# Bias rows as products, scores in four quadrants, values in column tiles, and one exponential over eight heads, in a two-layer attention and feed-forward kernel

**Trace summary.** One profiled execution on the slowest core, in us unless ns is written; L12 is line 12 of the kernel. 1 busy time (PEld: TensorE's weight loads), 2 busy tenths in 40 slices (PEclk: granted clock), 3 DMA queues, 4 the chain that ended last, 5 costly groups with the idle time before them and its releaser, 6 DMA issues.

```text
span 1303.8 us, 36624 instructions
## 1 busy us (share of the span) xinstructions
PE 1173.4 (90%) x12884; PEld 868.2 (67%) x12884; DVE 1123.0 (86%) x3503; ACT 1000.3 (77%) x3586; POOL 731.3 (56%) x404
## 2 busy tenths in 40 slices
PE   4789999999999999999999999999999999999976
PEld 3566766766766676676676667667667676766652
DVE  4588998998889899889889989988988998998873
ACT  2478878788788888878878887787887888887762
POOL 2556556655655655665565565566556556556530
PEclk9899999999999999999999999999999999999996
DMA  3000000000000000000000000000000000000000
GB/s 85 16 8 18 10 17 16 8 16 16 8 16 16 12 12 16 16 8 16 16 10 14 16 16 9 16 16 8 16 16 8 16 16 14 10 16 14 8 6 7
DMA packets 45100, 19.73 MB, mean 15 GB/s; under 512 B 9541, under 2 KB 44679, under 8 KB 45066
## 3 DMA queue, kind: packets, MB, share of 16 engines
q1 hardware_dynamic: 44202, 19.03, 5.3%
q10 hardware_dynamic: 864, 0.26, 0.1%
HBM read 15.08 MB, written 4.19 MB: 15 GB/s over the span
## 4 chain that ended last, share of the span: by engine, by line
PE 50%; ACT 33%; DVE 7%; issue 5%; POOL 3%; SPq 0%; DMA 0%; DVEq 0%; POOLq 0%
PE bank L599 39%; ACT c_E L474 15%; PE bank L602 11%; ACT b_E L458 8%; ACT d_XP L383 3%; ACT b_PT L383 2%; POOL ln_r L330 2%; ACT b_O L383 1%; ACT b_xn L510 1%; DVE ln_mv L934 1%; ACT c_OT L383 1%; DVE b_cmp L970 1%; DVE ln_n L946 0%; DVE bank L1088 0%; DVE b_cmp L971 0%
## 5 line engine op out<-in xcount | busy, mean ns | idle before, releaser
L352 POOL TENSOR_TENSOR z_P<-b_O,b_cf 128x2560 f32<-128x2560 f32 x64 | 290.8, 4543 | 25.1 <-DVE b_cf L1027 25.1
L344 POOL TENSOR_TENSOR b_VP<-b_wv,b_GX 128x2560 f32<-128x2560 f32 x64 | 286.7, 4479 | 31.7 <-DVE b_wv L987 31.7
L336 POOL TENSOR_TENSOR a_xb<-xin,a_bv 128x128 f32<-128x128 f32 x64 | 29.1, 455 | 393.9 <-DVE x L962 393.9
L474 ACT ACTIVATE c_E<-bank,c_max 128x64 f32<-128x64 f32 x1024 | 233.6, 419 | 0.6 <-DVE c_max L998 0.6
L599 PE MATMUL bank<-W1K,d_XP 128*128 128x512 f32 x384 | 185.6, 620 | 0.0
L383 ACT ACTIVATE b_O<-bank 128x260 f32<-128x260 f32 x128 | 42.6, 384 | 135.0 <-PE bank L599 135.0
L599 PEld LDWEIGHTS bank<-W1K,d_XP 128*128 128x128 f32 x384 | 69.1, 193 | 78.1 <-issue 78.1
L458 ACT ACTIVATE b_E<-bank,b_max 128x64 f32<-128x64 f32 x512 | 116.7, 417 | 1.4 <-DVE b_max L993 1.2
L330 POOL TENSOR_TENSOR ln_r<-ln_v,halfneg 128x3 f32<-128x3 f32 x68 | 59.0, 868 | 83.9 <-DVE ln_v L941 80.0
L1005 DVE TENSOR_TENSOR z<-z_P 128x1280 f32<-128x1280 f32 x64 | 102.8, 1606 | 0.3 <-POOL z_P L352 0.3
L998 DVE TENSOR_REDUCE c_max<-bank 128x8 f32<-128x512 f32 x128 | 87.3, 684 | 10.6 <-PE bank L599 10.6
(11 more groups left out here) (172 smaller groups left out, 3394.5 us busy)
## 6 DMA issues: line engine op xcount, KB each, us to landing
cin<-ctx_dram SPq DMA_DIRECT2D x128, 64.0 KB, 1.9
xin<-x_dram SPq DMA_DIRECT2D x64, 64.0 KB, 1.8
out_dram<-y SPq DMA_DIRECT2D x64, 64.0 KB, 1.6
mrow<-mask_dram SPq DMA_DIRECT2D x64, 4.1 KB
m_wk<-m_wk_dram SPq DMA_DIRECT2D x1, 256.0 KB, 2.9
m_wq<-m_wq_dram SPq DMA_DIRECT2D x1, 256.0 KB, 3.1
w1raw<-w_dram SPq DMA_DIRECT2D x1, 256.0 KB
w2raw<-w_dram SPq DMA_DIRECT2D x1, 256.0 KB
```

Source lines behind the costliest of these rows:

```text
L344: sig(nc.gpsimd.tensor_tensor(b_VP[:, :, :, :], g, v, ALU.mult), "b_VP")
L352: sig(nc.gpsimd.tensor_tensor(z_P[:, :, :, :], a, c, ALU.mult), "z_ZP")
L474: last = nc.scalar.activation(c_E[:, h, g % J4, g // J4, :], bk[:, g * SEQ:(g + 1) * SEQ], ACT.Exp, bias=c_max[:, h, g:g + 1])
```

**Starting point.**

- median of 3 runs: 1305.44 us (1304.34 to 1305.7)
- the profiled execution: 1305.55 us, span 1303.8 us
- TensorE matmul, busy: 1173.4 us (90%), 12884 instructions
- VectorE, busy: 1123.0 us (86%), 3503 instructions
- ScalarE, busy: 1000.3 us (77%), 3586 instructions
- GpSimd, busy: 731.3 us (56%), 404 instructions
- chain that ended last, by engine: PE 50%, ACT 33%, DVE 7%, issue 5%, POOL 3%
- transpose of c_ON, one tile (two instructions): 0.33 us each, mean
- transpose of the context for block c, one instruction: 0.27 us, mean
- copy of the transposed output, c_OT: 0.28 us
- mask of the ranks, b_mask: 0.20 us

**Computes.**

```python
x = x + a(_layernorm(x))   # one-head cross attention to ctx_1024, with biases bq, bk, bv
x = x + b(_layernorm(x))   # 8 heads of 64; values and outputs gated by the top 2 of 5 experts
x = x + c(_layernorm(x))   # 16-head cross attention (heads of 8) to ctx_1024, masked, Wo, bo
x = x + d(_layernorm(x))   # quantised linear 128->512, 3-tap conv over tokens, silu, linear 512->128

# b
scores = einsum('bhid,bhjd->bhij', q * scale, k); probs = softmax(scores)
attn = einsum('bhij,bhjd->bihd', probs, v)
# c
scores = where(mask, einsum('bnlh,bnph->bnlp', qm, km) / sqrt(8), -1e8)
out = einsum('bnlp,bnph->bnlh', softmax(scores), vm)          # 16 heads of 8
out = out.transpose(0, 2, 1, 3).reshape(B, L, 128) @ Wo.T + bo
```

**Change tried.** It does these things.

- The biases of block a's values and of block c's output are no longer added by GpSimd to the residual. Each is a bfloat16 product of a matrix whose first three rows are ones with a bias split into three parts, accumulated into the same PSUM region. The residual x of block a is loaded a second time by DMA. The constant operands with 2 or 3 rows are padded to 128.
- Block b's scores go to two PSUM banks and to all four quadrants of TensorE in turn. VectorE adds the negated maxima to the scores in PSUM (b_shift), and ScalarE takes one exponential over 512 columns.
- The gate mask (b_mask) is folded into the instructions that use it. ScalarE makes tanh + 1 in an instruction of its own (b_tanh1).
- Block c's transposed context isn't transposed again: block a's copy of it is kept and handed on by two DMA transfers inside SBUF.
- Block c's values are multiplied as stationary column tiles of 32, with the transposed probabilities moving, so that the output comes out transposed. The sums come from products with ones, spread over the same rows. The transpose of the output (c_turno) and its copy (c_ot) go.
- The lists of all engines are written anew.

```diff
-        bank = [... psum_tensor(f"bank{i}", [P, 512], F32) for i in range(8)]
-        bA, b0, b1, b2, c0, c1, d0, d1 = bank
+        bank = [... psum_tensor(f"bank{i}", [P, 512], F32) for i in range(6)]
+        bA, b2, c0, c1, d0, d1 = bank
+        b01 = ctx.enter_context(nc.psum_tensor("bank_b01", [P, 1024], F32))
+        b0, b1 = b01[:, 0:512], b01[:, 512:1024]
...
# SyncE
-            def load1(t, i):
-                edge(sp, "c_T", t - 1)
-                sp.dma_start(cin1[i][:, :], ctx_rows[bass.ds(t * TOK, TOK), :]).then_inc(c_in[i], 16)
...
+            def load2(t, i):
+                need(sp, "a_x1", t - 1)
+                sp.dma_start(xres[i][:, :], x_rows[bass.ds(t * TOK, TOK), :]).then_inc(r_in[i], 16)
+            def keep(t, i):
+                need(sp, "a_XT", t + 1)
+                earlier_dma(sp, ct_in, t, i, 2)
+                sp.dma_start(ctxT[i][:, :], a_XT[:, 1, :]).then_inc(t_in[i], 16)
+            def hand(t, i):
+                sp.wait_ge(t_in[i], one_dma(t, i))
+                edge(sp, "c_qkv", t - 1)
+                sp.dma_start(c_CT[i][:, :], ctxT[i][:, :]).then_inc(ct_in[i], 16)
...
# GpSimd
-            def a_bias(t, i):
-                sig(nc.gpsimd.tensor_tensor(a_xb[:, :], xin[i][:, :], a_bv[:, :], ALU.add), "a_xb")
-            def c_bias_add(t, i):
-                sig(nc.gpsimd.tensor_tensor(c_xb[:, :], x2[i][:, :], c_bias[:, :], ALU.add), "c_xb")
...
# ScalarE
+            def b_tanh1(t, i):
+                need(act, "b_th", t + 1)
+                sig(nc.scalar.activation(b_t1[:, :], b_th[:, :], ACT.Copy, bias=1.0), "b_t1")
...
             def b_exp(t, i):
-                need(act, "b_max", t + 1)
-                for g in range(8):
-                    last = nc.scalar.activation(b_E[:, g * SEQ:(g + 1) * SEQ], b0[:, g * SEQ:(g + 1) * SEQ], ACT.Exp,
-                                                bias=b_max[:, g:g + 1])
-                sig(last, "b_E")
+                need(act, "b_sh", t + 1)
+                shifted = b01[:, :].rearrange("p (a x) -> p a x", a=2)[:, :, 0:256]
+                sig(nc.scalar.activation(b_E[:, :].rearrange("p (a x) -> p a x", a=2), shifted, ACT.Exp), "b_E")
...
-            def c_ot(t, i):
-                need(act, "c_OT", t + 1)
-                copy(c_OT[:, :], c1[:, 0:P], "c_OTs")
...
# TensorE
             def c_turn(t, i):
-                turn(c0[:, 0:P], c_xn[:, :])
-                sig(turn(c0[:, P:2 * P], cin1[i][:, :]), "c_T")
+                sig(turn(c0[:, 0:P], c_xn[:, :]), "c_T")
...
             def a_proj(t, i):
-                sig(mm(bA[:, 2 * P:3 * P], a_XT[:, 1, :], a_wv[:, :]), "a_qkv")
+                mm(bA[:, 2 * P:3 * P], a_XT[:, 1, :], a_wv[:, :], True, False)
+                sig(mm(bA[:, 2 * P:3 * P], ones3[:, :], AB[:, :], False, True), "a_qkv")
...
-                mm(d1[:, :], onesb[0:3, :], CB[:, :], True, False)
+                mm(d1[:, :], ones3[:, :], CB[:, :], True, False)
...
             def b_scores(t, i):
-                for j in range(J0):
+                for j in range(J0 // 2):
                     for b in range(2):
                         toks = slice(b * SEQ, (b + 1) * SEQ)
-                        for hh in range(2):
-                            rows = slice(64 * hh, 64 * hh + 64)
-                            last = mm(b0[rows, (2 * j + b) * SEQ:(2 * j + b + 1) * SEQ],
-                                      b_Q[rows, j, toks], b_K[rows, j, toks])
+                        at = slice((2 * j + b) * SEQ, (2 * j + b + 1) * SEQ)
+                        for half, bk in enumerate((b0, b1)):
+                            for hh in range(2):
+                                rows, out = slice(64 * hh, 64 * hh + 64), slice(64 * (hh ^ half), 64 * (hh ^ half) + 64)
+                                jj = j + half * (J0 // 2)
+                                last = mm(bk[out, at], b_Q[rows, jj, toks], b_K[rows, jj, toks])
...
             def c_values(t, i):
-                for g in range(J1):
+                for m in range(2):
                     for s in range(2):
-                        rows = slice(64 * s, 64 * s + 64)
-                        last = mm(c0[rows, g * 2 * VW:(g + 1) * 2 * VW], c_PT[:, g, rows],
-                                  c_V[:, J4 * (2 * s + g // J4) + g % J4, :, :].rearrange("p b d -> p (b d)"))
+                        for k in range(4):
+                            mm(c0[32 * k:32 * k + 32, m * SEQ:(m + 1) * SEQ], c_V[:, k + 4 * m, 32 * s:32 * s + 32],
+                               c_PT[:, 2 * k + s, m * SEQ:(m + 1) * SEQ], s == 0, s == 1)
+                for s in range(2):
+                    for k in range(4):
+                        last = mm(c0[32 * k:32 * k + 32, P:2 * P], c_ones[:, s, :], c_PT[:, 2 * k + s, :], s == 0, s == 1)
                 sig(last, "c_O")
...
-            def c_turno(t, i):
-                need(pe, "c_n", t + 1)
-                sig(turn(c1[:, 0:P], c_ON[:, :, :, :].rearrange("p b j d -> p (b j d)")), "c_OT")
-
             def c_down(t, i):
-                need(pe, "c_OTs", t + 1)
-                for b in range(2):
-                    rows = slice(64 * b, 64 * b + 64)
-                    for s in range(2):
-                        last = mm(c0[rows, 0:P], c_OT[rows, s * SEQ:(s + 1) * SEQ], c_wo[rows, s, :], s == 0, s == 1)
+                need(pe, "c_n", t + 1)
+                mm(c0[:, 0:P], ones3[:, :], OB[:, :], True, False)
+                for m in range(2):
+                    for b in range(2):
+                        rows = slice(64 * b, 64 * b + 64)
+                        last = mm(c0[rows, 0:P], c_OT[:, m * SEQ:(m + 1) * SEQ], c_wo[:, m, b, :], False, m == 1)
                 sig(last, "c_out")
...
# VectorE
-                sig(v.scalar_tensor_tensor(x1[i][:, :], bA[:, 2 * P:3 * P], a_small[:, 2:3], a_xb[:, :],
+                sig(v.scalar_tensor_tensor(x1[i][:, :], bA[:, 2 * P:3 * P], a_small[:, 2:3], xres[i][:, :],
                                            ALU.mult, ALU.add), "a_x1")
...
-            def b_masks(t, i):
-                sig(v.tensor_scalar(b_mask[:, :], b_rank[:, :], 1.5, None, ALU.is_lt), "b_mask")
...
+            def b_shift(t, i):
+                need(dve, "b_max", t + 1)
+                m = b_max[:, :].rearrange("p (a g) -> p a g", a=2).unsqueeze(3).broadcast_to([P, 2, 4, SEQ])
+                sig(v.tensor_tensor(b_groups, b_groups, m, ALU.add), "b_sh")
...
             def c_recips(t, i):
-                sig(v.reciprocal(c_r[:, :, :].unsqueeze(3), c_out[:, :, :, HD:VW]), "c_r")
+                sig(v.reciprocal(c_r[:, :], c0[:, P:2 * P]), "c_r")
             def c_normalise(t, i):
-                sig(v.tensor_tensor(c_ON[:, :, :, :].rearrange("p b j d -> p j b d"), c_out[:, :, :, 0:HD],
-                                    c_r[:, :, :].unsqueeze(3).broadcast_to([P, J1, 2, HD]), ALU.mult), "c_n")
+                sig(v.tensor_tensor(c_OT[:, :], c0[:, 0:P], c_r[:, :], ALU.mult), "c_n")
```

More of the change, by code:

```diff
@@ L17 @@
 LN_EPS = 1e-5
+FILLS_FIRST, FILLS = 9, 22
 H0, DH, E = 8, 64, 5
@@ L78, in sem @@
             return ctx.enter_context(nc.semaphore(name))
-        bank = [ctx.enter_context(nc.psum_tensor(f"bank{i}", [P, 512], F32)) for i in range(8)]
-        bA, b0, b1, b2, c0, c1, d0, d1 = bank
+        bank = [ctx.enter_context(nc.psum_tensor(f"bank{i}", [P, 512], F32)) for i in range(6)]
+        bA, b2, c0, c1, d0, d1 = bank
+        b01 = ctx.enter_context(nc.psum_tensor("bank_b01", [P, 1024], F32))
+        b0, b1 = b01[:, 0:512], b01[:, 512:1024]
         ident = sb("ident", [P, P])
@@ L110, in moe_transformer @@
         W2T = sb("W2T", [P, HC, P], BF16)
[L111 to L114, removed]
+        bias3 = sb("bias3", [3, HID + P])
+        ab_h, ab_h2, ab_nr = sb("ab_h", [3, P], BF16), sb("ab_h2", [3, P], BF16), sb("ab_nr", [3, P])
+        cb_h, cb_h2 = sb("cb_h", [3, HID + P], BF16), sb("cb_h2", [3, HID + P], BF16)
+        cb_nr, cb_low = sb("cb_nr", [3, HID + P]), sb("cb_low", [3, 1])
+        CB = sb("CB", [P, HID], BF16)
         xin = [sb(f"xin{i}", [P, D]) for i in range(2)]
+        xres = [sb(f"xres{i}", [P, D]) for i in range(2)]
         cin = [sb(f"cin{i}", [P, D]) for i in range(2)]
-        cin1 = [sb(f"cin1_{i}", [P, D]) for i in range(2)]
+        ctxT = [sb(f"ctxT{i}", [P, TOK]) for i in range(2)]
+        c_CT = [sb(f"c_CT{i}", [P, TOK]) for i in range(2)]
         mrow = [sb(f"mrow{i}", [MR, TOK], U8) for i in range(2)]
@@ L139, in moe_transformer @@
         b_K = sb("b_K", [P, J0, TOK])
-        b_th, b_wv = (sb(n, [P, NG]) for n in ("b_th", "b_wv"))
+        b_th, b_t1, b_wv = (sb(n, [P, NG]) for n in ("b_th", "b_t1", "b_wv"))
         b_cmp = sb("b_cmp", [P, 2 * H0, E, E - 1])
-        b_rank, b_mask = sb("b_rank", [P, 2 * NG]), sb("b_mask", [P, 2 * NG])
+        b_rank = sb("b_rank", [P, 2 * NG])
         b_VP = sb("b_VP", [P, H0, E, DH])
@@ L207, in sig, with one_dma, earlier_dma @@
             return ins.then_inc(ev[name], 1)
+        def one_dma(t, i):
```

(72 more changed lines are left out.)

472 lines of the change are left out of this document (228 added, 244 removed).

**Effect.** New time over old: 1.0057, so slower.

The changed kernel takes 1311.02 us (1310.17 to 1312.55, six runs) against 1304.89 us for the kernel before in the same comparison: ratio 1.0057, 95% interval 1.0038 to 1.0076. It is slower by about 0.6%, where 1267 us had been forecast. One of the six runs of the kernel before took 1640.9 us, and the ratio leaves it out.

A forecast was written before the change was run, and what follows sets the result against it. The prediction took TensorE to set the pace before and VectorE to be the new limit, at about 18.7 us per tile with gaps. About 0.6 us less on each of 64 tiles made 38 us less: 1267 us, range 1228 to 1310.

The forecast's parts named there:

- the size of the reciprocal: VectorE, reciprocal of block c's sums: running it over 128 columns adds 0.1 us per tile.
- the forecast's own sum: VectorE: b_shift 0.69 us, mask of 0.20 gone, reciprocal 0.1 more; +0.6, reaching 17.9 us per tile.
- VectorE's total as the limit: Loop: VectorE's 17.9 us plus some 0.8 us of gaps; the tile can't go under about 18.7 us.
- its sum of 0.6 us: Loop: about 0.6 us less per tile, over 64 tiles 38 us less, with VectorE as the new limit.
- TensorE's work: TensorE, per tile: stays about even, with two transposes (0.6 us) gone and value and bias products costing more.
- The 48 value and sum products: TensorE, block c's values: 32 products at 35 ns become 48 at 36 to 40 ns, 0.6 to 0.8 us more.
- The scores in four quadrants: TensorE, score products in quadrants: save perhaps 0.2 us.
- TensorE's waits: TensorE, per tile: its waits shrink by 0.5 us or more.
- The wait for block c's transposed output: TensorE: this wait, 1.1 us over two tiles, goes.
- ScalarE's exponentials: ScalarE: eight become one over 512 columns, priced by the tanh at 0.59 us; 1.2 us less per tile.
- The rival that was named: Value products: 32-column tiles don't overlap, 60 to 120 ns each, tile over 1 us longer, about 1375 us; slower: chance 0.15.

**Why the kernel came out slower and not 3% faster.**

**The main cause.** The turn of the loop stayed at 19.16 us, where 18.6 had been forecast, although TensorE and ScalarE had less work. The largest part of this that a run isolates is one VectorE instruction. The reciprocal of block c's sums runs over 128 columns instead of 16, since the sums now come spread over 128 columns, takes 953 ns instead of 258, and stands on the chain that one turn has to pass. With it cut to 16 columns, which scales the heads by the wrong sums but changes no other work, the changed kernel took 1292.9 us instead of 1311.0, and the turn was 18.92 us. With the column-tile values put alone into the kernel before, it took 1351.7 us against 1307.6, and with the short reciprocal 1303.9: 48 us from this instruction alone. The other 0.3 us of the missing gain per turn is not VectorE's. With the short reciprocal the loop is held by a chain that lies almost wholly on ScalarE and TensorE (9.1 and 9.0 us of a turn, VectorE 0.25), and the forecast had no term for it.

**The step that failed: the size of the reciprocal.** The forecast put it at 0.1 us more for 112 more columns, about what a plain pass would take. It is 0.70 us more, 6.2 ns a column, where the 512-column shift in PSUM takes 690 ns, 1.3 ns a column. With 0.7 us in place of 0.1 the forecast's own sum gives VectorE 18.5 us, 19.3 with the gaps, and so no gain. That would have been near the result, but by luck, as the next step shows.

**The step that failed: VectorE's total as the limit.** The forecast added up VectorE's work, 17.9 us, and 0.8 us of gaps, called 18.7 us per tile the new limit, and took it that the turn would fall to it (its sum of 0.6 us even goes 0.1 us below). By this rule the kernel with the short reciprocal, with 17.5 us of work on VectorE, would have a turn of 18.3 us; it was 18.92. With a reciprocal of 0.69 us put back behind the tile's last instruction VectorE was busy 942 of 1000 us again, as in the changed kernel, and the turn was 18.94. Its chain from one set of block c's scores to the next, 18.87 us, has no VectorE piece: 9.95 us of it are on ScalarE and 8.35 on TensorE. The loop is a ring: one tile's turn passes from engine to engine, each of which works down a fixed list, and the turn is as long as the longest way round, not as the busiest engine's work. The kernel before shows what this makes of a price. With the column-tile values put into it VectorE stood idle 2.0 us in each turn, and yet the reciprocal's 0.70 us cost 0.73 us of the turn (19.85 against 19.12).

**The shift and the single exponential.** The shift of block b's scores on VectorE, 0.69 us per tile, is what lets one exponential do for eight. Put alone into the kernel before, the two took 1317.5 us, and without the shift (so with wrong weights) 1287.5: 30 us for the shift against the 20 us that the exponential brings. That was measured in the kernel before only. In the changed kernel the pair pays: with both undone it took 1385.5 us, 74 us more. There the eight exponentials stand on the chain with 1.64 us where the single one has 0.49, and the 1.3 us by which the turn grows is little more than this difference.

**What was right but did not pay.** TensorE's work fell from 17.9 to 16.9 us per tile; it had been forecast as even. The 48 value and sum products overlap and take 1.3 us, 0.2 more than the 32 before; 0.6 to 0.8 us more had been forecast. The scores in four quadrants take 0.69 us instead of 1.15. None of this shortened the turn. TensorE's waits, which were to shrink by 0.5 us, grew: it is idle 2.3 us of each turn, where it was 1.3. The wait for block c's transposed output, 0.55 us per tile, was to go; in its place TensorE waits 0.73 us for the normalised output (38.0 us over 52 tiles for the matmuls, 50.2 for the weight loads), which stands behind the reciprocal. ScalarE's exponentials shrank by 1.0 us in a row, where 1.2 had been forecast (678 ns for the single one, 590 forecast).

**The 6 us by which it is slower.** The loops are even, 19.18 and 19.16 us, and at tile 57 the changed kernel is 1.2 us ahead. It loses 7.2 us on the next tile, in the lists behind the loop (the drain), and gets 1.6 of them back by the end, so that the two profiled executions differ by 4.4 us. On that tile the written order puts block b's coefficients, which release GpSimd's 4.54 us product, ahead of a three-column VectorE instruction of the layer norm. That instruction started 0.07 us after GpSimd's and took 4.49 us instead of 0.12. With the two exchanged the kernel took 1304.0 us, ratio 0.9986 to the kernel before. The Trainium skill, "SBUF — State Buffer", section "SBUF: two separate sides", says that a VectorE instruction with two SBUF inputs and a GpSimd instruction that reads SBUF exclude each other for a whole instruction. By that rule the stall is what it must be; the trace agrees, 4.49 us against 4.54, and the exchange confirms it.

**The rival that was named.** The forecast's way to a slower kernel was that column tiles of 32 don't overlap and the tile grows by over 1 us. They do overlap: the kernel is slower for other reasons.

**What stays open.** Of the 44 us between forecast and result the reciprocal explains 18 and the drain 4 to 7, each from its own run; both together were not run, but the kernel with the short reciprocal still has a 4.49 us stall at the same place. The other 20 us or so are the ring: with the short reciprocal it holds the turn at 18.9 us, and 3.8 us of it are ScalarE's copies and norms up to block c's query. Moving four of these instructions to where the kernel before has them made it 10 to 14 us slower (1325.1 us), so this stretch isn't loose by itself; which order would be better was not found. What the shift costs in the changed kernel wasn't measured. The context by DMA and the bias products weren't tried alone. The chain of the changed kernel from 600 to 640 us has no piece of GpSimd or of a DMA in it.

**What to carry to other kernels.**

In a loop of engines with fixed lists, price each addition by where it stands on the chain of one turn, not by its engine's total. An addition to an engine that stands idle for part of each turn can cost its full length, and the same work a few places on next to nothing. The price also changes with the lists: the exchange of eight exponentials for a shift and one lost 10 us in the kernel before and is worth 74 us in the changed one. Before spreading a quantity over more columns to save a transpose, look at what each operation on it costs per column; a reciprocal isn't a multiply. When lists are rewritten, look for short instructions that come out many times longer than elsewhere: one such pair in the wrong order cost 4.4 us here, most of the measured difference.

**What the runs showed of the hardware.**

- The reciprocal on VectorE takes 258 ns for 16 columns and 953 ns for 128, both from PSUM, and 0.69 us for 88 columns in SBUF.
- A VectorE instruction with both tensor inputs in SBUF took 4.49 us instead of 0.12 beside a GpSimd product of 4.54 us that had started 0.07 us earlier; started 0.35 us ahead of it, it took 0.16 us.
- Float32 products on four column tiles of 32, 64 columns wide, come out at 20 ns each with a duration of 222 ns; with 128 columns, at 38 ns (1.2 us for 32).
- Products of 64 by 64 in four quadrants come out at 22 ns each (1.4 us for 64) where alternation between two quadrants gave 36 (73.5 us for 2048).
